# Pairwise products of projected features: the three input loads read from three packed DRAM tensors

**Profile.** One profiled execution on the slowest core, in us unless ns is written; L12 is line 12 of the kernel. 1 busy time (PEld: TensorE's weight loads), 2 busy tenths in 40 slices (PEclk: granted clock), 3 DMA queues, 4 the chain that ended last, 5 costly groups with the idle time before them and its releaser, 6 DMA issues.

```text
span 102.6 us, 535 instructions; the slowest of 8 cores (101.7 to 102.6 us)
## 1 busy us (share of the span) xinstructions
PE 24.1 (23%) x160; PEld 20.0 (20%) x160; DVE 71.6 (70%) x77; ACT 11.6 (11%) x29; POOL 0.7 (1%) x6
## 2 busy tenths in 40 slices
PE   0199999999920000000000000000000000000000
PEld 0077888888910000000000000000000000000000
DVE  0049999999999999999999999999994000000000
ACT  5034334443320000000000000000000000000000
POOL 2000000000000000000000000000000000000000
DMA  2999999999999999999999999999998999888994
GB/s 53 317 260 365 418 371 357 329 346 369 369 353 356 371 347 347 334 360 360 357 349 346 353 358 342 355 345 360 346 356 329 351 327 367 330 333 343 350 379 161
DMA packets 4610, 34.66 MB, mean 338 GB/s; under 512 B 512, under 2 KB 640, under 8 KB 2944
## 3 DMA queue, kind: packets, MB, share of 16 engines
q1 hardware_dynamic: 4608, 34.64, 95.0%
HBM read 2.13 MB, written 32.51 MB: 338 GB/s over the span
## 4 chain that ended last, share of the span: by engine, by line
DVE 67%; DMA 6%; issue 2%; DVEq 0%; SPq 0%
DVE products L256 67%; DMA W_x_sb<-x 6%; SPq L142 0%; DVEq L90 0%; DVEq L253 0%; DVEq L243 0%; DVEq L238 0%
## 5 line engine op out<-in xcount | busy, mean ns | idle before, releaser
L256 DVE TENSOR_TENSOR products<-xw_sb,x_sb 128x192 f32<-128x192 f32 (+23 forms) x42 | 36.0, 939 | 0.0
L256 DVE TENSOR_TENSOR products<-xw_sb,W_x_sb 128x896 f32<-128x896 f32 (+27 forms) x30 | 31.1, 1118 | 0.0
L189 PE MATMUL xw_ps<-W_x_sb,xT_sb 64*128 64x64 f32 x124 | 15.4, 425 | 0.0
L189 PEld LDWEIGHTS xw_ps<-W_x_sb,xT_sb 64*128 64x128 f32 x124 | 13.9, 324 | 2.7 <-issue 2.3
L256 DVE TENSOR_TENSOR products<-xw_first,W_x_sb 128x960 f32<-128x960 f32 (+3 forms) x5 | 4.6, 965 | 6.6 <-PE xw_first L189 6.1
L219 ACT COPY xw_sb<-xw_ps 128x256 f32<-128x256 f32 (+2 forms) x18 | 5.3, 346 | 9.6 <-PE xw_ps L189 9.6
L212 ACT COPY xT_sb<-xT_ps 128x512 f32<-128x512 f32 (+2 forms) x10 | 5.0, 501 | 7.6 <-PE xT_ps L175 7.6
L175 PE MATMUL xT_ps<-identity,W_x_sb 128*128 128x128 f32 x16 | 4.7, 433 | 4.5 <-DMA W_x_sb<-W_x 4.5
L175 PE MATMUL xT_ps<-identity,x_sb 128*128 128x128 f32 x16 | 4.5, 431 | 0.0
L175 PEld LDWEIGHTS xT_ps<-identity,W_x_sb 128*128 128x128 f32 x16 | 2.8, 213 | 4.9 <-issue 4.4
L175 PEld LDWEIGHTS xT_ps<-identity,x_sb 128*128 128x128 f32 x16 | 2.9, 216 | 0.5
## 6 DMA issues: line engine op xcount, KB each, us to landing
out<-products SPq DMA_DIRECT2D x2, 2112.0 KB, 12.9
out<-products SPq DMA_DIRECT2D x5, 768.0 KB, 4.3
out<-products SPq DMA_DIRECT2D x1, 2368.0 KB, 12.4
out<-products SPq DMA_DIRECT2D x1, 2240.0 KB, 14.3
out<-products SPq DMA_DIRECT2D x1, 1984.0 KB, 16.8
out<-products SPq DMA_DIRECT2D x1, 1792.0 KB, 18.0
out<-products SPq DMA_DIRECT2D x2, 832.0 KB, 6.3
out<-products SPq DMA_DIRECT2D x1, 1600.0 KB, 9.4
```

The lines of the kernel that those rows point to most:

```text
L189: done = nc.tensor.matmul(to, xT_sb[s % 2][rows, m, :], W_sb[rows, :], start=True, stop=True)
L256: last = nc.vector.tensor_tensor(products[:, place:place + n, :], one.to_broadcast([LANES, n, E]), x_sb[t][:, j:j + n, :], ALU.mult)
```

**Old kernel.**

| | before |
|---|---|
| time, median of 3 runs | 104.81 us (104.68 to 105.17) |
| profiled execution, its own time | 104.36 us |
| its span, slowest core (all cores) | 102.6 us (101.7 to 102.6) |
| granted TensorE clock, all cores | 1.000 |
| busy: DVE, PE, ACT | 71.6 us, 24.1 us, 11.6 us |
| HBM read, written | 2.13 MB, 32.51 MB |
| mean rate over the span | 338 GB/s |

**Task.**

```
B, F, E = 2048, 32, 64            # r_x: (2048, 32, 64) f32, W: (64, 64) f32
i_idx, j_idx = jnp.triu_indices(32, k=1)          # 496 pairs with i < j
xw = jnp.einsum('bfe,ed->bfd', x, W)
y  = xw[:, i_idx, :] * x[:, j_idx, :]             # (2048, 496, 64) f32
```

**Modification.** Each load gets a DRAM tensor of its own that holds just what it reads, in the order in which it reads it: `x0_0` (W and features 0 to 7 of the first tile, as W_x before), `x0_1` (features 8 to 31 of the first tile) and `x1_0` (the second tile). The tensor x is gone. The host cuts the inputs. The places in SBUF, the sizes, the order of issue, the semaphores and all that follows stay. LOAD_CUTS lists the boundaries, and `load_pieces` turns them into the same three ranges of features.

```diff
--- before.py
+++ after.py
@@ -24,13 +24,19 @@
 LANES = 128
 GROUP = 8
 FIRST_STEPS = (2, 2, 4)
-FIRST_LOAD = 8
+LOAD_CUTS = ((0, 8, 32), (0, 32))
 
 PAIR_CUTS = ((7, 18, 31, 46, 61, 75), ())
 FEATURE_CUTS = ((3, 4, 5, 6, 8, 11, 15, 20), ())
 TAPER = (62, 56, 50, 45, 40, 36, 32, 29, 26, 24, 24, 24, 24, 24)
 IN_FLIGHT = 2
 ALIGN = 256
+
+
+def load_pieces(t):
+
+    cuts = LOAD_CUTS[min(t, len(LOAD_CUTS) - 1)]
+    return list(zip(cuts, cuts[1:]))
 
 
 def store_cuts(t, F):
@@ -56,26 +62,28 @@
     return chunks
 
 
-def pairwise_interaction_kernel(nc: bass.Bass, x: bass.AP, W_x: bass.AP, out: bass.AP):
-
-
-
-
-
-    B, F, E = x.shape
+def pairwise_interaction_kernel(nc: bass.Bass, parts: list[list[bass.AP]], out: bass.AP):
+
+
+
+
+
+    B, _, E = out.shape
+    F = LOAD_CUTS[0][-1]
     PAIRS = F * (F - 1) // 2
     TILES = B // LANES
     TWOS = GROUP // 2
     assert B % LANES == 0 and 2 * E == LANES and F % GROUP == 0 and TWOS * LANES == 512
 
-    x_tiles = x.rearrange("(t p) f e -> t p f e", p=LANES)
+    assert PAIRS == out.shape[1]
+
     out_tiles = out.rearrange("(t p) q e -> t p q e", p=LANES)
 
     cuts = [store_cuts(t, F) for t in range(TILES)]
     chunks = [pair_pieces(F, cuts[t]) for t in range(TILES)]
     chunks_before = [sum(len(chunks[u]) for u in range(t)) for t in range(TILES)]
 
-    loads = [[(0, FIRST_LOAD), (FIRST_LOAD, F)] if t == 0 else [(0, F)] for t in range(TILES)]
+    loads = [load_pieces(t) for t in range(TILES)]
 
     steps = [(0, sum(FIRST_STEPS[:s]), n) for s, n in enumerate(FIRST_STEPS)]
     steps += [(t, f, GROUP) for t in range(TILES) for f in range(0, F, GROUP)][1:]
@@ -139,12 +147,13 @@
 
         @block.sync
         def _(sp):
-            sp.dma_start(W_x_sb[:, 0:1 + FIRST_LOAD, :], W_x).then_inc(x_landed[0][0], 16)
+            start, end = loads[0][0]
+            sp.dma_start(W_x_sb[:, 0:1 + end, :], parts[0][0]).then_inc(x_landed[0][0], 16)
             for t in range(TILES):
                 for n, (start, end) in enumerate(loads[t]):
                     if (t, n) == (0, 0):
                         continue
-                    sp.dma_start(x_sb[t][:, start:end, :], x_tiles[t, :, start:end, :]).then_inc(x_landed[t][n], 16)
+                    sp.dma_start(x_sb[t][:, start:end, :], parts[t][n]).then_inc(x_landed[t][n], 16)
 
             for t in range(TILES):
                 for c in range(len(chunks[t])):
@@ -260,10 +269,10 @@
 
 
 def build_program(nc, rows, F, E):
-    x = nc.dram_tensor("x", (rows, F, E), F32, kind="ExternalInput").ap()
-    W_x = nc.dram_tensor("W_x", (LANES, 1 + FIRST_LOAD, E), F32, kind="ExternalInput").ap()
+    parts = [[nc.dram_tensor(f"x{t}_{n}", (LANES, end - start + ((t, n) == (0, 0)), E), F32, kind="ExternalInput").ap()
+              for n, (start, end) in enumerate(load_pieces(t))] for t in range(rows // LANES)]
     out = nc.dram_tensor("out", (rows, F * (F - 1) // 2, E), F32, kind="ExternalOutput").ap()
-    pairwise_interaction_kernel(nc, x, W_x, out)
+    pairwise_interaction_kernel(nc, parts, out)
 
 
 def kernel(r_x, L0_rec_W):
@@ -280,7 +289,10 @@
     W2 = np.concatenate([W, W], axis=0)[:, None, :]
     inputs = []
     for c in range(CORES):
-        own = np.ascontiguousarray(x[c * rows:(c + 1) * rows])
-        inputs.append({"x": own, "W_x": np.concatenate([W2, own[:LANES, :FIRST_LOAD]], axis=1)})
+        tiles = x[c * rows:(c + 1) * rows].reshape(rows // LANES, LANES, F, E)
+        parts = {f"x{t}_{n}": np.ascontiguousarray(tiles[t][:, start:end])
+                 for t in range(rows // LANES) for n, (start, end) in enumerate(load_pieces(t))}
+        parts["x0_0"] = np.concatenate([W2, parts["x0_0"]], axis=1)
+        inputs.append(parts)
     r = run_bass_kernel_spmd(nc, inputs, core_ids=list(range(CORES)))
     return np.concatenate([r.results[c]["out"] for c in range(CORES)], axis=0)
```

**Predicted.** The prediction took the DMA engines, with 34.64 MB on one queue, as the bound. From 104.81 us it took 0.15 us, an even chance of 0.26 us, giving 104.66 us; it predicted 104.7 us, 8 times in 10 between 103.9 and 105.3 us.

**Effect.** Run time stayed within half a per cent, up by 0.47%.

| | before | after |
|---|---|---|
| time, median of 22 runs each | 104.68 us (104.14 to 105.67) | 105.11 us (104.78 to 105.86) |
| ratio after / before, 95% interval | | 1.0047 (1.0031 to 1.0063) |
| profiled execution, its own time | 104.36 us | 105.68 us |
| its span, slowest core (all cores) | 102.6 us (101.7 to 102.6) | 103.9 us (101.4 to 103.9) |

The change costs 0.43 us. The mean span of the eight cores is 102.28 us over 29 runs of the kernel before, taken beside the experiments, and 102.81 us over the 22 runs of the kernel after, 0.53 us more, and the two profiled executions are typical by this measure (102.26 and 102.80 us).

The account below looks back on a forecast made before the run.

Parts of the forecast that it names:

- What bounds the kernel: After the opening, the DMA engines: 34.64 MB on one queue, 95.0% of the span of sixteen engines, set the end.
- early gains or losses of rate come through: Loads at the start: a gain beyond VectorE's 0.54 us of wait can still reach the end, at an even chance.
- One reading: End of the span: VectorE is done before the last quarter, and the stores left waiting fill the rest.
- gaps between the rows cost rate: Second load, 4 to 6 us: packed reads a tenth faster would save 0.26 us; even chance, so about 0.15 us.
- The way to slower: Opening loads collide more, second lands 0.7 us later, all stores shift, 105.5 us; slower by over 0.5% had chance 0.18.
- other places: The three loads' new memory addresses: they would collide more with each other and with the other cores' reads.
- The size: Whole kernel: 104.81 less 0.15 is 104.66 us, predicted as 104.7 us; within 0.5% had chance 0.58.

**Why the prediction was right about the bound and wrong about the sign.**

**The main cause.** The packed tensor puts the rows of the second load 6144 bytes apart instead of 8192, and the loads then run slower. That edit alone, made to the kernel before, gave a ratio of 1.0055 (1.0026 to 1.0084) and took the mean rate of the cores from 2 to 10 us from 297 to 276 GB/s; the full change measured 1.0047 (1.0031 to 1.0063) and 273 GB/s. With the three tensors kept and only the distance put back to 8192 bytes, the ratio was 1.0012 (0.9985 to 1.0040) and the rate 295 GB/s. The mean span of the eight cores shows it most sharply: 102.28 us before, 102.31 us with the distance put back, 102.81 us after the change, 102.83 us with that edit alone. The loss sits in a few long packets. The median packet of the second load took 244 ns before and 234 ns after, but of its 128 packets 11.1 a core instead of 1.2 took over 1 us.

**What bounds the kernel: right.** The forecast was that one saturated queue of 34.64 MB sets the end, and that early gains or losses of rate come through because the queue has no slack later. The trace after has the same bytes, the same mean of 359 GB/s from 10 to 60 us, and 351 against 352 GB/s from 60 to 100 us. The 0.19 MB missing at 10 us are worth 0.53 us at that rate; the mean span of the cores grew by 0.53 us and the time of the slowest by 0.43 us. One reading was slightly off: VectorE was said to be done before the last quarter of the span, which begins at 76.95 us, but its last products, from 74.51 us on for 3.69 us, ended at 78.2 us. Stores still filled the 24.4 us behind it, so the bound stands. The Trainium skill, "HBM Reference", section Specifications, puts the share of a core at about 358 GB/s when both cores of a pair stream; the 359 GB/s from 10 to 60 us agrees.

**The step that failed: gaps between the rows cost rate.** The slow stretch between 4 and 6 us (283 and 215 GB/s on one core) was put down in part to the 2048 unread bytes between the rows, with an even chance that packing would quicken it, and 0.15 us of gain was booked. The sum held no term for a loss, though slower by over half a per cent had a chance of 0.18. The sign was wrong. In that very stretch the mean of the cores fell from 262 to 201 GB/s, and the 6144-byte packets went from 354 to 415 ns, although they read back-to-back rows. The rows before the change showed a low rate; they did not show its cause. From 4 to 6 us all eight kernels measured, packed or not, ran at 201 to 267 GB/s, well below the 359 GB/s of later.

**The way to slower: right in part.** It held that the loads would collide more because they sit in other places, that the second load would land 0.7 us later, and that the time would be 105.5 us. Slower reads did happen. But the second load landed after 6.35 us instead of 6.30 us, and VectorE began behind it at 7.54 instead of 7.51 us (means of the cores). The third load, which nobody waits for at that time, took 9.16 instead of 8.81 us. So the loss did not travel by a later VectorE, but by the bytes: the stores follow on the queue of the loads. With the packed tensors declared in reverse order VectorE began at 7.91 us, 0.4 us later still, and the mean span was 102.86 us, no more than the change cost anyway. And "other places" is not what did it, as far as the runs can tell. Own tensors with the old distance were as quick as before (295 GB/s), and packed tensors declared in reverse as slow as the change (273 GB/s). The term was one of distance between rows, and the forecast had counted that distance on the side of gain.

**The size.** The forecast of 104.7 us was 0.4 us low. The measured 105.11 us lies in the range of 103.9 to 105.3 us, and 0.47% is within the half per cent that was given the highest chance. That it lies there is luck, since the mechanism had the other sign: the change was a loss of 0.43 us, clear of zero by its interval, where a gain of 0.15 us was forecast.

**What stays open.** Why 8192 bytes are fast. Of the distances tried, second load against third, only 8192 against 8192 was fast; 6144, 10240 and 16384 against 8192, and 10240 against 10240, were slow (ratios 1.0033 to 1.0103). Neither gaps, nor equal distances, nor equal places modulo 8192 bytes explain all of these alone. A condition that joins two of them (equal distances that are also multiples of 8192 bytes) fits, but is only argued: both loads at 16384 bytes were not run. Where the tensors lie in memory was not observed either. An edit of the distance also changes the size of a tensor, and perhaps with it the places of others; that such a move plays no part is argued from three sets of packed tensors that were all slow, and not shown by addresses. Why about ten packets a core then take over 1 us is open too.

**What to carry to other kernels.**

A load that reads 6144 bytes per partition was not made quicker here by packing its source. The layout in DRAM changed how long some of the packets took at unchanged size and number, so a change of layout has to be timed, whatever sign it seems to have. Where one queue is busy from the first load to the last store, judge an edit of the loads by the bytes moved at a given moment, averaged over all cores, and not by when the next engine starts. When an effect is as small as the scatter of the slowest core, compare the mean span of all cores over all runs: here it parted every run of the quick kernels that listed its cores (102.60 us at most) from every run of the slower ones (102.67 us at least), where the intervals of the slowest core's ratio overlapped. And look at the longest packets beside the mean one. And a low rate in a stretch is a fact, its reason a guess, until something in the rows ties it to the part that the change touches.

**What the runs showed of the hardware.**

At equal packets, the distance between the rows of the second load moved the rate of eight cores that load at once from 295 and 297 GB/s (8192 bytes apart) to 273 to 276 GB/s (6144 bytes apart), and between 4 and 6 us from 262 and 267 to 201 to 205 GB/s. With one load packed and the third still read from the same tensor as before, the packets of the third went from 382 to 418 ns. The median packets stayed as they were (6144 bytes: 244 ns before, 234 ns after; 8192 bytes: 309 ns in both); of the 128 packets of the second load those over 1 us went from 1.2 to 11.1 a core.

With rows 16384 bytes apart the cores parted by their rates from 226 to 314 GB/s in the same 8 us, against 281 to 314 GB/s in the kernel before. Cores 0 and 1, 2 and 3, 4 and 5, 6 and 7 together moved 529 to 547 GB/s each, with 27 to 88 GB/s between the two of a pair.

The Trainium skill, "DMA: Bandwidth & Descriptors", section "Latency and other measured facts", tells of copies that lose rate when the rows lie a large power of two apart (512 KiB and more) and advises to pad or to lay tiles out contiguously. Its distances are far larger than these, and no run here shows them. At 8192 bytes a power of two was the fast distance, and the contiguous layout (6144 bytes), the padded one (10240 bytes) and the next power of two (16384 bytes) were all slower.
